# Attribute-sum steps shared out anew, and a last layer with two sum banks, a TensorE tile in every unit and chunked stores

### Which function is being tuned?

```python
# third layer: five sub-layers over the same graph (its attribute sums are taken once)
for l in range(5):
    edge_emb = ea_full @ edge_ws[l].T + edge_bs[l]
    hx = h @ weights[l]
    msg = norm * (hx[src] + edge_emb)
    out = segment_sum(msg, dst, N) + biases[l]
    h = out if l == 4 else relu(out)
x = layernorm(x + h)
# fourth layer: a product per edge of a gathered row and a mapped attribute
xw = x @ W
ew = edge_attr @ edge_w
out = segment_sum(xw[src] * ew, dst, N) + b
x = layernorm(x + out)
```

### What was edited?

- `FIRST_STEPS` goes from 6 to 4 and `STEPS_OF` gives steps 4 to 7 to chunk 0 of `edge0`, and only step 50 to chunk 6. In chunk 0 the units are multiplied from source tile 11 on.
- Ahead of `edge0` ACT writes only T, in one activation for each tile, with scale and shift that DVE makes beforehand. The state X is scaled in `edge1`, behind each `move`.
- The ends of `edge0` on DVE and ACT are reordered over its last three chunks.
- The fourth layer takes seven gathered tiles and one of PE's in all 101 units. Its sums use banks 0 and 1 in turn. DVE copies a bank out while the units of the next are running (`windows_out`), PE turns the four tiles of a chunk (`sums_turned`), and DVE adds, normalizes and releases a chunk (`finish`) at units 39, 54, 69, 84 and 99; SyncE stores it then. Chunks 5 and 6 are left for the end.

```diff
...
-HYB = 5 * 15 + 1
...
-FIRST_STEPS = 6
-STEPS_OF = [range(0, 0)] + [range(a, b) for a, b in ((6, 15), (15, 23), (23, 30), (30, 38), (38, 45), (45, NS))]
+FIRST_STEPS = 4
+STEPS_OF = [range(a, b) for a, b in ((4, 8), (8, 17), (17, 25), (25, 33), (33, 41), (41, 50), (50, NS))]
...
+        t_scale, t_shift = deg[:, DIS, :], deg[:, DISSQ, :]
...
+            def triples(lo, hi):
+                with sp.Fori(lo, hi) as i:
                     for r in range(3):
-                        unit(i * 3 + r, r, i * 3 + (r + 1 + base))
...
+                        unit(i * 3 + r, r, i * 3 + (r + 1 + NS))
+
+            def store(c, w):
+                whole = w if c + w < NT else w - 1
+                if whole:
+                    sp.dma_start(out[c * P:(c + whole) * P, :].rearrange("(j p) f -> p j f", p=P),
+                                 X[:, c:c + whole, :]).then_inc(stored, 16)
+                if whole < w:
+                    sp.dma_start(out[(NT - 1) * P:N, :], X[0:NLAST, NT - 1, :]).then_inc(stored, 16)
 
...
-            sp.dma_start(out[0:(NT - 1) * P, :].rearrange("(j p) f -> p j f", p=P),
-                         X[:, 0:NT - 1, :]).then_inc(stored, 16)
-            sp.dma_start(out[(NT - 1) * P:N, :], X[0:NLAST, NT - 1, :]).then_inc(stored, 16)
-            sp.wait_ge(stored, 32)
+            triples(0, 5 * 2)
+            for b in range(2, 6):
+                triples(5 * b, 5 * b + 5)
+                sp.wait_ge(out_ready, b - 1)
+                store(*CHUNKS[b - 2])
+            triples(30, NU // 3)
+            unit(NU - 2, 0, NU - 1 + NS)
+            sp.wait_ge(ea_taken, NU + NS)
+            first, full = (NU - 1) * U * P, ELU // U
+            sp.dma_start(ea_u[0:full, 1, :, :], ea_d[first:first + full * U, :].rearrange(
+                "(p t) k -> p t k", t=U)).then_inc(ea_in[1], 16)
+            sp.dma_start(ea_u[full:full + 1, 1, 0:ELU - full * U, :], ea_d[first + full * U:E, :].rearrange(
+                "(p t) k -> p t k", p=1)).then_inc(ea_in[1], 16)
+            sp.wait_ge(out_ready, 5)
+            store(*CHUNKS[4])
+            sp.wait_ge(out_ready, 6)
+            for c, w in CHUNKS[5:]:
+                store(c, w)
+            sp.wait_ge(stored, 16 * len(CHUNKS))
 
         def wide(ap, n):
 
...
+            with pool.Fori(0, NU // 3) as i:
                 for r in range(3):
-                    rows_of(r, i * 3 + (r + 1), HT)
-            for u in range(HYB // 3 * 3, NU):
-                rows_of(u % 3, u + 1, HT if u < HYB else U)
+                    rows_of(r, i * 3 + (r + 1))
+            rows_of(0, NU - 1)
+            rows_of(1, NU)
 
 
         @block.vector
...
             deviations()
-            link(v.scalar_tensor_tensor(out=sd[:, 1, :], in0=mv[:, :, 0], scalar=-1.0, in1=sd[:, 0, :],
-                                        op0=ALU.mult, op1=ALU.mult))
+            link(tt(t_scale, sd[:, 0, :], deg[:, DIS2, :], ALU.mult))
+            for to, scale in ((t_shift, t_scale), (sd[:, 1, :], sd[:, 0, :])):
+                link(v.scalar_tensor_tensor(out=to, in0=mv[:, :, 0], scalar=-1.0, in1=scale, op0=ALU.mult, op1=ALU.mult))
             v.sem_inc(set_up, 1)
...
-            for m in (len(CHUNKS) - 2, len(CHUNKS) - 1):
-                chunk_rest(1, m)
-            for m in (len(CHUNKS) - 2, len(CHUNKS) - 1):
-                chunk_last(1, m)
+            chunk_rest(1, len(CHUNKS) - 3)
+            chunk_rest(1, len(CHUNKS) - 2)
+            chunk_last(1, len(CHUNKS) - 3)
+            chunk_rest(1, len(CHUNKS) - 1)
+            chunk_last(1, len(CHUNKS) - 2)
+            chunk_last(1, len(CHUNKS) - 1)
             v.wait_ge(aug_rows, 64)
             link(v.memset(EWB[:, :, :], 0.0))
             v.sem_inc(ewb_zero, 1)
...
                 link(ins)
+
+            v.wait_ge(x_scaled, NT)
+            for m, (c, w) in enumerate(CHUNKS):
+                take("edge4", DIS2, final[m])
+                norm_tiles(c, w)
                 v.sem_inc(x_ready, 1)
 
...
-                    if h and hybrid:
+                    if h:
                         v.wait_ge(tile_in, k)
                     sl = G[:, r, 4 * h:4 * h + 4, :]
                     tt(sl, sl, ps[:, 7, :].rearrange("p (t f) -> p t f", t=4), ALU.mult).then_inc(msg_ready, 1)
                     if h == 0:
                         v.sem_inc(ea_taken, 1)
 
-            def got(u):
-
-                return sum(16 * (HT if w < HYB else U) for w in range(u % 3, u + 1, 3))
-
-            def product_alone(u):
-                product_unit(u, u % 3, u + 1, 2 * u + 1, got(u), u < HYB, u < HYB - 1, more=u + 3 < NU)
-
-            with v.Fori(0, HYB // 3) as i:
-                for r in range(3):
-                    product_unit(i * 3 + r, r, i * 3 + (r + 1), i * 6 + (2 * r + 1), i * (16 * HT) + 16 * HT, True, True)
-            for u in range(HYB // 3 * 3, NU):
-                product_alone(u)
-            v.wait_ge(gathered_used, NU + 3)
-            for b, lo, hi, node in copies:
-                link(v.tensor_copy(sum_t[:, node:node + hi - lo], ps[:, b, lo:hi]), False)
-            v.wait_ge(dve_done, n[0])
-            for b, lo, hi, node in adds:
-                link(tt(sum_t[:, node:node + hi - lo], sum_t[:, node:node + hi - lo], ps[:, b, lo:hi], ALU.add), False)
-            v.wait_ge(dve_done, n[0])
-            v.sem_inc(sum_taken, 1)
-            for m, (c, w) in enumerate(CHUNKS):
-                v.wait_ge(sum_done, m + 1)
-                link(tt(X[:, c:c + w, :], X[:, c:c + w, :], ps[:, m, 0:w * P].rearrange("p (t f) -> p t f", t=w), ALU.add))
-                stats_of(c, w)
-            norm(X)
-            v.sem_inc(out_ready, 1)
+            def triples(lo, hi):
+                with v.Fori(lo, hi) as i:
+                    for r in range(3):
+                        product_unit(i * 3 + r, r, i * 3 + (r + 1), i * 6 + (2 * r + 1), i * (16 * HT) + 16 * HT)
+
+            def last_units(lo, hi):
+                for u in range(lo, hi):
+                    product_unit(u, u % 3, u + 1, 2 * u + 1, 16 * HT * (u // 3 + 1), ahead=u + 2 < NU, more=u + 3 < NU)
+
+            def windows_out(b):
+
+                v.wait_ge(gathered_used, min(UB * b + UB, NU) + 3)
+                _, lo, hi, node = copies[b]
+                link(v.tensor_copy(sum_t[:, node:node + hi - lo], ps[:, b % 2, lo:hi]), False)
+                for _, lo, hi, node in adds[b - 1:b] if b else []:
+                    link(tt(sum_t[:, node:node + hi - lo], sum_t[:, node:node + hi - lo], ps[:, b % 2, lo:hi], ALU.add), False)
+                v.wait_ge(dve_done, n[0])
+                v.sem_inc(sum_taken, 1)
+
+            def finish(ms):
+
+                for m in ms:
+                    c, w = CHUNKS[m]
+                    v.wait_ge(sum_done, m + 1)
+                    link(tt(X[:, c:c + w, :], X[:, c:c + w, :],
+                            ps[:, 2 + m // 6, 0:w * P].rearrange("p (t f) -> p t f", t=w), ALU.add))
+                    stats_of(c, w)
+                c = CHUNKS[ms[0]][0]
+                norm_tiles(c, sum(CHUNKS[m][1] for m in ms))
+                v.sem_inc(out_ready, 1)
+
+            triples(0, 6)
+            windows_out(0)
+            triples(6, 11)
+            windows_out(1)
+            for b in range(2, 6):
+                triples(5 * b + 1, 5 * b + 3)
+                finish([b - 2])
+                triples(5 * b + 3, 5 * b + 6)
+                windows_out(b)
+            triples(31, 32)
+            last_units(96, 99)
+            finish([4])
+            last_units(99, NU)
+            windows_out(6)
+            finish([5, 6])
 
 
         @block.scalar
...
             for j in range(NT):
-                act.activation(X[:, j, :], X[:, j, :], ACT.Identity, scale=sd[:, 0, j:j + 1],
-                               bias=sd[:, 1, j:j + 1]).then_inc(x_scaled, 1)
-                if j:
-                    act.wait_ge(x_scaled, j)
-                    act.activation(T[:, j - 1, :], X[:, j - 1, :], ACT.Copy, scale=deg[:, DIS2, j - 1:j])
-                if j % 4 == 3:
-                    step_parts(j // 4)
-            act.wait_ge(x_scaled, NT)
-            act.activation(T[:, NT - 1, :], X[:, NT - 1, :], ACT.Copy, scale=deg[:, DIS2, NT - 1:NT]).then_inc(x_ready, 1)
+                ins = act.activation(T[:, j, :], X[:, j, :], ACT.Identity, scale=t_scale[:, j:j + 1], bias=t_shift[:, j:j + 1])
...
                 move(k0 + m)
-            for m in (n_c - 2, n_c - 1):
-                take(k0 + m)
-                chunk_first(1, m)
-            for m in (n_c - 2, n_c - 1):
-                chunk_mid(1, m)
+            take(k0 + n_c - 3)
+            chunk_first(1, n_c - 3)
+            take(k0 + n_c - 2)
+            chunk_first(1, n_c - 2)
+            chunk_mid(1, n_c - 3)
+            take(k0 + n_c - 1)
+            chunk_first(1, n_c - 1)
+            chunk_mid(1, n_c - 2)
+            chunk_mid(1, n_c - 1)
+
+            def state(j):
+
```

(150 more changed lines are left out.)

### What does the profiler show before the change?

How to read it: one execution, slowest core, us unless ns; L and a number is a source line. 1 busy time by engine, 2 the same in 40 slices (tenths; PEclk the granted TensorE clock), 3 DMA queues, 4 the chain that set the end, 5 groups by cost and what they waited for, 6 DMA issues and landing times.

```text
span 2784.8 us, 68879 instructions
## 1 busy us (share of the span) xinstructions
PE 2404.3 (86%) x28409; PEld 1827.2 (66%) x28409; DVE 1623.0 (58%) x2888; ACT 748.0 (27%) x1747; POOL 734.3 (26%) x761
## 2 busy tenths in 40 slices
PE   4599898869888886999999999889999999987673
PEld 3488544437777775445454554489999999986563
DVE  8989546876998896774000011377666666642124
ACT  2355581005777776332111120110000000000000
POOL 3000000000000000000000000077777777777772
PEclk9555799985888887997999999999999999975655
DMA  5100002580000000110000000122222222222221
GB/s 153 46 0 0 16 1 97 176 127 2 4 4 4 4 4 20 29 37 16 1 1 0 1 1 0 32 56 59 60 61 61 60 60 60 60 59 57 56 56 41
DMA packets 99320, 110.07 MB, mean 40 GB/s; under 512 B 37823, under 2 KB 71780, under 8 KB 98856
## 3 DMA queue, kind: packets, MB, share of 16 engines
q1 hardware_dynamic: 74093, 54.12, 7.8%
q0 software_dynamic: 25024, 52.94, 7.1%
HBM read 101.23 MB, written 8.14 MB: 39 GB/s over the span
## 4 chain that ended last, share of the span: by engine, by line
PE 46%; POOL 20%; issue 13%; DVE 13%; DMA 2%; ACT 2%; SPq 1%; DVEq 1%; POOLq 0%; ACTq 0%
PE quick_ps L1568 23%; POOL quick_big L567 20%; PE quick_ps L1664 3%; PE quick_ps L1642 3%; PE quick_ps L1506 3%; PE quick_ps L1765 3%; PE quick_ps L1630 3%; DVE quick_hot_high L925 2%; PE quick_ps L1513 2%; PE quick_ps L1811 1%; PE quick_ps L1800 1%; DVE quick_hot_high L752 1%; PE quick_ps L1546 1%; SPq L396 1%; DMA quick_big<-quick_low 1%
## 5 line engine op out<-in xcount | busy, mean ns | idle before, releaser
L567 POOL DMA_INDIRECT quick_big<-quick_table,quick_idx x732 | 707.2, 966 | 1955.5 <-DMA quick_table<-quick_T 1728.4
L1568 PE MATMUL quick_ps<-quick_A,quick_T 128*128 128x512 fp8e4 (+1 forms) x2625 | 541.2, 356 | 10.3 <-DVE quick_T L796 10.1
L1568 PEld LDWEIGHTS quick_ps<-quick_A,quick_T 128*128 128x128 bf16 x2625 | 217.4, 98 | 244.1 <-issue 20.1
L1765 PE MATMUL quick_ps<-quick_T,quick_A 128*128 128x128 bf16 x5700 | 357.3, 220 | 7.6 <-DVEq L1081 7.6
L1800 PE MATMUL quick_ps<-quick_big 128*128 128x128 f32 x1616 | 272.4, 320 | 93.7 <-DVE quick_big L1102 83.2
L1765 PEld LDWEIGHTS quick_ps<-quick_T,quick_A 128*128 128x128 bf16 x5700 | 339.7, 98 | 10.4 <-DVEq L1081 7.8
L1800 PEld LDWEIGHTS quick_ps<-quick_big 128*128 128x128 f32 x1616 | 233.8, 223 | 118.7 <-DVE quick_big L1102 101.7
L1058 DVE TENSOR_TENSOR quick_A<-quick_ps,quick_node_id 128x640 bf16<-128x640 f32 x385 | 288.5, 815 | 24.8 <-PE quick_ps L1759 22.4
L1102 DVE TENSOR_TENSOR quick_big<-quick_big,quick_ps 128x512 f32<-128x512 f32 x202 | 138.6, 686 | 183.3 <-PE quick_ps L1800 164.0
L1811 PE MATMUL quick_ps<-quick_big 128*128 128x76 f32 x1616 | 239.6, 311 | 0.0
L1811 PEld LDWEIGHTS quick_ps<-quick_big 128*128 128x128 f32 x1616 | 228.8, 226 | 5.0
(11 more groups left out here) (221 smaller groups left out, 2640.3 us busy)
## 6 DMA issues: line engine op xcount, KB each, us to landing
quick_big<-quick_low SPq DMA_DIRECT2D x101, 256.0 KB, 3.7
quick_big<-quick_table,quick_idx POOLq DMA_INDIRECT x732
quick_big<-in_edge_attr_dram SPq DMA_DIRECT2D x50, 128.0 KB, 2.1
quick_big<-in_edge_attr_dram SPq DMA_DIRECT2D x100, 64.0 KB, 1.8
quick_wlist<-quick_big SPq DMA_DIRECT2D x1, 2080.0 KB, 7.4
quick_T<-quick_wlist SPq DMA_DIRECT2D x1, 2080.0 KB, 19.2
quick_table<-quick_T SPq DMA_DIRECT2D x6, 256.0 KB, 2.3
out_dram<-quick_X SPq DMA_DIRECT2D x1, 1536.0 KB
```

The costliest lines, as they stand in the source:

```text
L567: pool.indirect_dma_start(out=out_of(r, t), out_offset=None, in_=table[:, :], in_offset=bass.IndirectOffsetOnAxis(ap=idx[:, r, t:t + 1], a ...
L1568: ins = mm(p_bank(k)[:, 0:wide_n], parts[:, j, part, :], A8[:, j, c * P:c * P + wide_n], start=(j == 0 and part == 0), stop=(j == NT - 1 a ...
L1765: ins = mm(ps[:, 6, 0:P], hot_src[:, r, j, :], T3[:, j, k, :], start=(j == 0 and k == 0), stop=(j == NT - 1 and k == 2))
```

### What were the times without the change?

| what | value |
|---|---|
| median of 3 runs | 2786.79 us |
| profiled execution, its own time | 2786.63 us |
| its span in the trace | 2784.8 us |
| mean granted TensorE clock | 0.852 |
| PE busy | 2404.3 us (86%) |
| DVE busy | 1623.0 us (58%) |
| ACT busy | 748.0 us (27%) |
| POOL busy | 734.3 us (26%) |

### What happened to the run time?

Run time went down by 2.5%.

The changed kernel takes 2717.47 us in the median (four runs, 2708.3 to 2726.04); the kernel before took 2786.84 us beside it (2785.95 to 2793.12). The ratio is 0.9747, 95% interval 0.9717 to 0.9776: 2.5% faster, about 69 us.

The account below looks back on a forecast made before the run. The prediction took seven-tile units as nearly bound by both POOL's gathers and PE, and summed 2786.8 - 45 (units) - 28 (end) - 14 (`edge0`) + 6 (interruptions) = 2706 us, within 2690 and 2735.

Parts of the forecast that it names:

- 81 forecast: All changed stages: 45 us less in units, 28 at the end, 14 around `edge0`, against 6 us more for interruptions.
- the base from which the forecast subtracted: Whole kernel: the 2786.8 us of the kernel before, from which the forecast gains were taken.
- Units at 8.86 us each, 45 us less: Fourth-layer walk: all 101 units at 8.86 us give 895 us instead of 942.5, 48 less, counted as 45.
- nearly bound by both: Seven-tile units of the fourth layer: POOL's 523 gathers in 662 us and PE's 631.59 us busy both nearly bound them.
- the 10.7 us of the late units: Eight-tile units late in the fourth layer: 10.7 us each, with PE's clock at 0.57.
- The forecast's way to a slower kernel: Fourth layer: interruptions stall PE, clock stays half, 101 units take 1081 us, kernel about 2883 us; chance of slower 0.02.
- Interruptions, 6 us: Fourth-layer walk: copying, adding, normalizing interrupt DVE some 5 us per bank; mostly absorbed, little PE slack, 6 us more.
- 39 us were forecast for the walk: Fourth-layer walk: the 45 us gained on units, less 6 us for interruptions.
- The end, 28 us less: After the last product: 40.3 us shrink to an estimated 12 with five of 25 tiles and one short bank left.
- Start and end of `edge0`, 14 us less: Third layer: `edge0` starts 10 us earlier, its end gains some 5 us, partly spent in chunk 0; together 14.

### Why was the prediction right on the walk and on edge0, and too low by 11 us?

The forecast was 2706 us within 2690 to 2735, with the kernel faster; 2717.47 was measured. Of the 11 us between them 4 lie in the stages that were changed (77 us gained for 81 forecast) and 7 in the base from which the forecast subtracted.

Three stretches are told apart below, with their lengths in one traced execution of each kernel: the walk (the 101 units of the fourth layer, from its first gather to its last product), the end (from there to the end of the span), and the shared part (up to the last product of the second layer, where both kernels run the same instructions).

**Main cause of the gain.** The walk is paced by GpSimd's gathers, 1.25 us from one to the next, and the change issues 707 of them instead of 732, as TensorE (PE) makes the eighth tile of the last 25 units too. The walk went from 942.1 to 904.2 us, 37.9 us less. Putting the eighth gather back in the last 23 units, with TensorE kept busy at a granted clock of 0.99, made those units 9.99 us instead of 8.80 and the walk 26.3 us longer; leaving the eighth tile out altogether, with TensorE's clock at 0.60, left them at 8.71 us. There the pace follows the gathers, not the clock.

**Units at 8.86 us each, 45 us less: right in size, half-named in cause.** The forecast took 8.86 us from the seven-tile units and called them "nearly bound by both" engines. The runs decide it: GpSimd sets 8.78 us, and where gathers lie ready PE, busy for 25.00 of 25.00 us, does a unit in 8.28. The forecast also took the 10.7 us of the late units as one price. They were 10.45 us, of which eight gathers explain 10.0; the other 0.45 goes with one gather per unit that starts while DVE makes its one-hot windows and lasts 1.42 us in place of 0.95. The 25 late units lost about 11 us in that way. Both together, 25 gathers of 1.25 us and these 11, are 42 us; the interruptions take the 6 us of the next paragraph back.

The forecast's way to a slower kernel gave all units the same 10.7 us if TensorE's clock stayed at half. That is the price of eight gathers, not of the clock. A unit with PE's tile fills PE at full clock, and at half of it eight products took 2.08 us in place of 1.11 and sixteen sums 3.54 in place of 2.01; by these ratios it would take some 15 us, an estimate that no run tests.

**Interruptions, 6 us: the size right, without a working.** The forecast had VectorE (DVE) absorb most of the copying, adding and normalizing among the units, and put 6 us on the rest without a sum. With all chunks turned, added and normalized behind the walk instead of among its units, the walk was 6.3 us shorter (897.9 us). An interrupted unit takes up to 12.9 us, but the following ones 8.28 instead of 8.78, until the gathers set the pace again: what is lost is regained from PE's half microsecond of slack. The copies of the banks stayed among the units in that run, so their cost is not in the 6.3 us and was not measured. With the 45 us of the units, 39 us were forecast for the walk and 37.9 measured.

**The end, 28 us less: the mechanism right, what remains priced too low.** It went from 40.3 to 16.7 us, 23.6 less; 12 us had been expected to remain, without a split. The chain of what ended last shows DVE, PE and ScalarE (ACT) taking 7 us from the last copy of a bank to the last scaled tile:

```profile
2702.75 0.56 DVE quick_T L1139
2703.31 0.12 DVE quick_T L1141
2703.53 1.13 PE quick_ps L1873 x4
2704.68 0.70 DVE quick_X L1150
2705.41 0.89 DVE quick_stats L865 x4
2706.31 0.38 DVE quick_mv L868 x4
...
2708.19 1.37 DVE quick_X L1053 x5
```

That is done at 2709.6, and the span ends at 2719.4: 9.8 us for two issues, a chunk of 256 KB and the last rows of 27. The store of everything took 14.6 us in the kernel before (2770.2 to 2784.8), and 13.7 when it was put back. With less than a fifth of the bytes two thirds of the time are left; the forecast's 12 us had room for some 5. The trace tells why: the packets of the store lie between 2710.6 and 2713.1 us, and between 2771.1 and 2778.3 in the kernel before. Behind them 6.2 and 6.6 us pass in which no engine computes. Windows view of these stretches, after and before (stretch, length, busy times of PE, PEld, DVE, ACT and POOL, then PEclk, DMA share and GB/s):

```profile
2713.20:2719.40 6.20, 0.00 (x0) 0.00 (x0) 0.00 (x0) 0.00 (x0) 0.00 (x0) 0.50 0.03 8
```

```profile
2778.30:2784.80 6.50, 0.00 (x0) 0.00 (x0) 0.00 (x0) 0.00 (x0) 0.00 (x0) 0.50 0.04 11
```

In all eight traces this tail is 5.6 to 6.6 us, with a small last store and with a large one. Storing in chunks did not shorten it, and the forecast had no term for it.

**Start and end of `edge0`, 14 us less: right.** 15.4 us measured, and 15.6 with the third layer's half of the change alone, which took 2768.67 us against 2785.47. 8.7 us lie ahead of `edge0`, where ACT's second activation per tile and two of six steps are gone; no run parts the two. Some 5.5 us lie in `edge0` with its steps shared out anew: at its end PE had waited for DVE at a granted clock of 0.50, and now runs at 1.00.

**What was missing: the layers before the change.** The step that failed is the base of the sum. The forecast took 2786.8 us as fixed, from three runs within 1 us, and added only differences. The shared part took 1088.1 us in the profiled execution of the kernel before and 1099.6 in that of the changed one. Most of the difference lies in the neighbour pass of the second layer. Windows view of that pass, before and after (columns as above):

```profile
714.00:1088.00 374.00, 320.04 (x9277) 286.54 (x9276) 327.80 (x575) 264.29 (x684) 0.00 (x0) 0.82 0.02 4
```

```profile
714.00:1088.00 374.00, 318.23 (x9253) 284.27 (x9251) 328.19 (x566) 265.16 (x684) 0.00 (x0) 0.80 0.02 4
```

The granted clock is 0.82 and 0.80, and from its first product to its last the pass took 374.1 and 381.3 us. In the traces of six variants the shared part ended at 1089.8, 1096.8, 1089.0, 1092.6, 1088.7 and 1097.7 us, and the kernel before, run again beside them, took between 2774.46 and 2795.31 us. So a part of the 11.5 us is scatter; one trace of each kernel does not say how much. With the shared part of the kernel before, the changed one would have had 2786.8 - 76.9, about 2710 us; its lowest run was 2708.3.

Whether the new fourth layer moves the earlier ones by a few microseconds stays open. Of the six kernels that have it, four ended the shared part at 1092.6 to 1099.6 us and two near 1089; the two without it at 1088.1 and 1089.8. The medians lean the same way: in all six the gain in the median is less than what the stages behind the shared part gained in the trace, by 7.5, 6.7, 4.0, 7.3, 1.4 and 3.2 us, and with the third layer's half alone by 0.8. With four runs to most medians that is a hint and no proof.

### What carries over to other kernels?

Find the engine that sets the pace by its distance from instruction to instruction, not by its busy share or by a neighbour's clock: here GpSimd's 1.25 us times the number of gathers gave the unit in every variant to about 0.1 us, but for the long gather of the kernel before. Work put among such units is cheap (taken out of the end it shortened it by 18.6 us, the smaller last store included, and it cost 6.3 us in the walk) as long as the pacing engine can run ahead of it by a ring of buffers and the others have some slack to catch up; here PE had 0.5 us a unit. Before the end is cut short, look in the trace for what stays of it whatever is stored: here some 6 us. And compare stage by stage from marks inside the program: a shared part that differs by 10 us from one execution to another hides a 12 us effect in the medians, while the stretches between marks behind it repeat to within 2 us.

### What did the runs show of the hardware?

- A gather issued by GpSimd that starts while VectorE runs a TENSOR_TENSOR with two f32 operands in SBUF (128x608, 0.78 us) ends 1.60 us after that operation began: in the kernel before starts 0.11, 0.20 and 0.40 us into it came with durations of 1.49, 1.40 and 1.20 us, and in all eight traces the 217 gathers that started 0.07 to 0.6 us into it ended 1.59 to 1.62 us after its start. Those that started within its first 0.03 us (5) or after 0.6 us (27) lasted 0.94 to 1.00 us. If the gather starts first, neither is longer. The loss came in each of the 25 late units with the old fourth layer, in two traces, and with 1 to 6 gathers in the last 25 units with the new one; that the fixed period of the old units keeps the phase of the two is a reading that no run tests. The Trainium skill, page "SBUF — State Buffer", section "Who interferes with whom", says that a VectorE operation with both inputs in SBUF contends with GpSimd's reads, and infers that the writing of DMA descriptors is not held up by it. The trace agrees with the first: 35 of the 36 gathers that start inside the operation lasted over 1.1 us in place of 0.95. These gathers also read their indices from SBUF; whether that read or the writing of the descriptors was held up, the traces do not tell, so they do not test the second.
- One wait of TensorE of 2.83 us was followed by a granted clock of 0.52 between 2161 and 2164 us, eight matmuls taking 2.08 us, and of 1.00 between 2169 and 2172 us, eight taking 1.11 us.
- From the end of the computing to the end of the span it took 9.8 us with a store of the last five tiles and 14.6 us with one of all 25. The packets of the store took 2.5 and 7.1 us of that, and 6.2 and 6.6 us lay behind the last packet.
